# Identity products whose results nobody reads, in TensorE's gaps at the two ends of a gated delta-rule block

### Which function is being tuned?

```python
h = _layernorm(x) * (1 + ca) + sa
x = x + ga * attn(h)             # 16 key heads, 2 value heads each, width 128
h = _layernorm(x) * (1 + cb) + sb
x = x + gb * ffn(h)              # 8 experts, 2 chosen, and a shared one
# attn, for each head:
q, k, v = silu(conv4(h @ W_qkv)); q, k = rmsnorm(q), rmsnorm(k)
T = solve_triangular(eye + M, eye)        # M from k, beta and the gates
for chunk in sequence:                    # the state is carried on
    v_new = T @ (v_beta - ... @ state)
    out   = q @ state + attn @ v_new
    state = state * exp(g_last) + k.T @ v_new
out = (rmsnorm(out) * norm_w * silu(z)) @ W_out
```

### What does the change do?

Before six of TensorE's steps, and at four places around the second norm, TensorE issues products of the 128x128 identity with 512 columns of `hT`, in float32, into a PSUM bank that nobody reads before it is written anew. They wait for nothing of their own, and no engine waits for them. In the first head there are 14 ahead of `S`, 14 ahead of the first `K`, 2 ahead of the first half of `v1` and 14 ahead of the second-issued half of `v0`. In the last head there are 8 ahead of `O` and 2 ahead of `Y`; around the norm 4, 5, 5 and 4.

```diff
+WARM = {(0, ("S",)): 14, (0, ("K", 0)): 14, (0, ("P", "v1", 0)): 2, (0, ("P", "v0", 0)): 14, (HQK - 1, ("O",)): 8, (HQK - 1, ("Y",)): 2}
+WARM_NORM = {"residual": 4, "squares": 5, "diagonal": 5, "scaled": 4}
...
+        def keep_warm(count, bank, moving):
+            for _ in range(count):
+                nc.tensor.matmul(bank, ident, moving, start=True, stop=True)
+
-        def ln_pe(pe, s, blk, nblk, mean_w, src, xc_sq, diag, ps_mean, ps_var, ready, products=None):
+        def ln_pe(pe, s, blk, nblk, mean_w, src, xc_sq, diag, ps_mean, ps_var, ready, products=None,
+                  warm=lambda at: None):
...
+            warm("squares")
...
+            warm("diagonal")
...
                 def step(n, s):
                     kind = s[0]
+                    keep_warm(WARM.get((n, s), 0), (bk1 if n == 0 else bk0)[:], hT[:, 0, 0:BLK])
...
+
+                def warm(at):
+                    keep_warm(WARM_NORM[at], psB[:, 3], hT[:, 0, SEQ - BLK:])
+
+                warm("residual")
-                ln_pe(pe, s_ln2, OWN, 1, means, x3, xsq, diag, psA, psB, lambda n: pe.wait_ge(s_x1, KT))
+                ln_pe(pe, s_ln2, OWN, 1, means, x3, xsq, diag, psA, psB, lambda n: pe.wait_ge(s_x1, KT), warm=warm)
+                warm("scaled")
```

### Where does the old version spend its time?

One profiled execution on the slowest core, in us unless ns is written; L12 is line 12 of the kernel. 1 busy time (PEld: TensorE's weight loads), 2 busy tenths in 40 slices (PEclk: granted clock), 3 DMA queues, 4 the chain that ended last, 5 costly groups with the idle time before them and its releaser, 6 DMA issues. The chain is left out here.

```text
span 1041.0 us, 30502 instructions; the slowest of 8 cores (1029.3 to 1041.0 us)
## 1 busy us (share of the span) xinstructions
PE 908.5 (87%) x9552; PEld 706.2 (68%) x9552; DVE 787.7 (76%) x1835; ACT 680.4 (65%) x1450; POOL 480.9 (46%) x400
## 2 busy tenths in 40 slices
PE   6837688999999999999999999999999999876498
PEld 4624566777677777777777777767777777664376
DVE  3425788898889898989898987898989898742221
ACT  1323676777778787878787777777777786642131
POOL 4023545464546564646464645464656464210021
PEclk8657698999999999999999999999999999997689
DMA  5033241424233424242424242333332422200420
GB/s 166 1 56 88 21 113 17 120 22 129 22 93 58 95 57 113 38 106 45 125 26 128 24 127 24 90 62 89 62 99 53 112 40 68 42 14 8 127 105 11
DMA packets 233854, 72.83 MB, mean 70 GB/s; under 512 B 181065, under 2 KB 223049, under 8 KB 231652
## 3 DMA queue, kind: packets, MB, share of 16 engines
q1 hardware_dynamic: 233700, 70.88, 30.0%
HBM read 49.23 MB, written 21.63 MB: 68 GB/s over the span
## 5 line engine op out<-in xcount | busy, mean ns | idle before, releaser
L703 PE MATMUL pp<-hT,wq 128*128 128x512 f32 (+1 forms) x448 | 200.8, 580 | 10.6 <-ACT vT L944 8.1
L1169 DVE SCALAR_TENSOR_TENSOR vT<-raw_v,cw,vT 128x1024 f32<-128x1024 f32 x96 | 155.0, 1614 | 2.3 <-ACT vT L944 0.5
L1393 POOL TENSOR_TENSOR gb<-gb,col 128x1024 f32<-128x1024 f32 x32 | 73.3, 2290 | 170.4 <-DVE last_sum L1175 170.4
L703 PEld LDWEIGHTS pp<-hT,wq 128*128 128x128 f32 x448 | 85.3, 197 | 73.9 <-issue 69.3
L1404 POOL TENSOR_TENSOR N<-gb,N 128x512 f16<-128x512 f32 x64 | 81.9, 1291 | 66.8 <-ACT N L987 66.6
L1050 ACT ACTIVATE yl<-bk,slc 128x128 f32<-128x128 f32 x224 | 70.1, 367 | 64.5 <-PE bk L842 63.9
L803 PE MATMUL tb<-T_transposed,XI 128*128 128x64 f16 x2304 | 96.9, 195 | 4.5 <-issue 2.3
L769 PEld LDWEIGHTS pp<-T,N 128*128 128x128 f16 x2304 | 84.2, 100 | 16.8 <-issue 10.9
L769 PE MATMUL pp<-T,N 128*128 128x64 f16 x2304 | 89.0, 196 | 6.4 <-DMA T<-block_inverses 5.1
L1265 DVE SCALAR_TENSOR_TENSOR R<-bk,neg,vs 128x128 f32<-128x128 f32 x224 | 67.7, 344 | 33.7 <-PE bk L822 33.2
L803 PEld LDWEIGHTS tb<-T_transposed,XI 128*128 128x128 f16 x2304 | 82.0, 99 | 16.1 <-issue 15.5
(11 more groups left out here) (228 smaller groups left out, 2142.1 us busy)
## 6 DMA issues: line engine op xcount, KB each, us to landing
gb<-gate_rows SPq DMA_DIRECT2D x16, 1024.0 KB, 4.9
n_rows<-gb SPq DMA_DIRECT2D x64, 256.0 KB, 3.5
wq<-in_wqkv SPq DMA_DIRECT2D x16, 512.0 KB, 4.3
block_inverses<-WH SPq DMA_DIRECT2D x32, 128.0 KB, 1.8
wz<-in_wz SPq DMA_DIRECT2D x16, 256.0 KB, 5.3
wo<-in_wo SPq DMA_DIRECT2D x16, 256.0 KB, 3.0
NB<-n_rows SPq DMA_DIRECT2D x16, 128.0 KB, 3.3
T<-block_inverses SPq DMA_DIRECT2D x128, 16.0 KB, 2.6
```

The lines of the kernel that those rows point to most:

```text
L703: last = mm(ps[:, 0:at.stop - at.start], wq[n % 2][:, kt, co:co + HD], hT[:, kt, at], start=(kt == 0), stop=(kt == KT - 1))
L1169: v.scalar_tensor_tensor(x, raw[t][:, k:k + x.shape[1]], w, x, ALU.mult, ALU.add).then_inc(s_conv[t], 1)
L1393: g_.tensor_tensor(gb[:, us, :], gb[:, us, :], col[n % 3][:, 0, us].unsqueeze(2).to_broadcast([P, GU, P]), ALU.subtract).then_inc(s_sub, 1)
```

### What were the times without the change?

| | |
|---|---|
| time, median of 3 runs | 1044.4 us (1039.62 to 1073.26) |
| profiled execution | 1042.59 us; span of its slowest core 1041.0 us |
| spans of the eight cores | 1029.3 to 1041.0 us |
| TensorE matmul busy | 908.5 us (87%) |
| VectorE, ScalarE, GpSimd busy | 787.7, 680.4, 480.9 us |
| mean granted TensorE clock, slowest core | 0.928 |

### What was expected?

TensorE, in order, mostly waits for other engines where the change acts; fillers outlasting their gaps delay the steps behind. First head about +4 us, tail about 0 to +1; it named 1047 us, between 1038 and 1057.

### Faster or slower?

New time over old: 1.0097, so slower.

The changed kernel takes 1053.18 us (median of 8 runs) against 1044.45 us for the kernel before; the ratio is 1.0097, 95% interval 1.0062 to 1.0133. The loss is about 10 us (0.0097 x 1044.45). All ratios and mean spans here leave out runs in which the cores of one die took longer at a lower granted clock; such runs raise the median before, so the ratio is a little more than the quotient of the medians. The time goes by the slowest of eight cores; a steadier measure is the mean of their eight spans, 1033.7 us before (25 runs) and 1044.4 us with the change (8 runs), 10.7 more. In the profiled execution (1050.96 us) the spans of the cores run from 1035.8 to 1049.2 us.

The account below looks back on a forecast made before the run.

Parts of the forecast that it names:

- third block: First head, 14 fillers ahead of the second half of `v0`: costs 4 us and returns 2.
- Price of a filler, and overrun: First head: 0.86 us a product at full clock, 14 fillers about 12 to 15 us, each big block overrunning by 4 to 7.
- The sums start some 6.5 us later: First head, sums of squares: delayed some 6.5 us by the fillers ahead, but run in half their 3.5 us.
- Win back some 5 us: First head, after the back-transposes' delay: transposes, key products and projections win back some 5 us.
- some 3: First head, first solve level: at full clock it gives back some 3 us.
- Tail: 0 to +1 us: Last head and norm: +2.6 and +0.6 us, -1.9, about +1.4 four times, -0.9 four times, some -3 in expert products.
- The way to the other side: First head: slack before loads and solve absorbs delays, only halved durations remain, about 5 us; kernel at 1039 us; no chance given.

### Why the prediction had the sign right and the size wrong

Main cause: in the first head the unread identity products (fillers) ahead of the sums of squares and ahead of the back-transposes stand in TensorE's order one behind the other, and together they reach 9.0 us past the point at which the back-transposes used to start (34.25 us instead of 25.22 after the gate product, the 128x256 product with which the first head begins); about 1 us of it comes back later. Without the 14 fillers ahead of the back-transposes alone, the first head lost 0.7 instead of 8.0 us, no more than it varied with nothing changed in it, and the whole kernel took 0.9985 (0.9958 to 1.0013) of the time before instead of 1.0097; the mean span of the eight cores was then 1.9 us over before instead of 10.7. The tail's fillers account for another 2.8 us.

The prediction said 1047 us, 2.6 us slower; it was about 10 us slower, 1053.18 us, inside the range. Its own terms, +4 us in the first head and 0 to +1 in the tail, put the kernel at 1048 to 1049 us, so the point that it named lies below its own sum. The step that failed is the win-back in the first head: about 8 us were put down for shorter instructions, and about 1 came back. That error of 7 us was partly made good by two others: the delays were put 1 us too high, and the third block, 2 us net in the forecast, cost about 0.5.

- *Price of a filler, and overrun.* The price was right, the overrun for two of the three big blocks: the sums of squares came 5.5 us late, and the back-transposes 6.4 us with the first block left out. Fillers at full clock take 0.86 to 0.87 us (12.18 us for 14), a block that begins at the low clock 12.7 to 14.8 us for 14, and nothing overtakes them. The Trainium skill ("TensorE: Matmul & The Clock Gate", section "Part 2: What happens when you issue a matmul") says that matmuls stay in program order; this trace agrees: the sums of squares wait 5.5 us for unread products.

- *"The sums start some 6.5 us later", as a delay of its own.* The size was near (5.5), the reading wrong. With the fillers ahead of the back-transposes left out, the sums were still 5.3 us late, and the back-transposes started 25.5 us after the gate product, where they had been (25.2). The sums had slack: GpSimd reads them only after its work on the gate rows, which a DMA releases. The kernel before showed this already (VectorE and GpSimd, core 6):

```profile
70.85 0.17 DVE L1191 TENSOR_SCALAR sums<-pp 128x10 f32<-128x10 f32 x1
76.40 1.09 POOL L1397 TENSOR_SCALAR_AFFINE_SELECT gb<-gb 128x1024 f32<-128x1024 f32 x1 [0.19 <-POOL gb L1393]
77.46 1.98 POOL L1379 TENSOR_TENSOR norm<-sums,expo 128x10 f32<-128x10 f32 x1
79.54 1.29 DVE L1199 TENSOR_TENSOR ktok<-pp,norm 128x512 f32<-128x512 f32 x2 [8.52 <-POOL norm L1379]
```

The sums were ready at 71.02 us and taken at 77.46; on the eight cores they lay ready for 4.1 to 6.4 us. The lateness costs only because a second block begins when the first stretch ends: without the first block the first head still lost 5.5 us, without the second 0.7.

- *"Win back some 5 us" in transposes, key products and projections, and "some 3" in the first solve level.* This failed, and most of the missed size is here. From the back-transposes to the next projections 1.1 us came back, from the projections to the solve level nothing (+0.2), behind it 0.1. The instructions did become shorter (1.04 for 1.94 us, 1.95 for 3.75), but others then waited. The twelve projection products ahead of the third block took 9.74 us on every core, where they had taken 9.74 to 12.81 before, and the wait for ScalarE behind them grew in turn. With the change, the key products wait for VectorE, which evicts 16 blocks at 0.34 us each, and on five of the eight cores the solve level waits 0.35 to 2.80 us for its load (core 4):

```profile
92.64 0.46 PE L761 MATMUL pp<-kT 128*128 128x128 f32 x2 [1.72 <-DVE gb L1223]
...
120.05 0.86 PE L780 MATMUL pp<-T,N 128*128 128x64 f16 x24 [0.35 <-DMA T<-block_inverses]
```

- *Third block (14 fillers ahead of the second half of `v0`): costs 4 us, returns 2.* Wrong. It costs about half a microsecond net. Its gap was taken as the 8.11 us of one core; the eight cores had 7.9 to 12.0 before, 9.7 in the mean. With the change but without this block TensorE waits 9.7 to 11.9 us at the same place, 10.8 in the mean, for ScalarE's eviction of the bank that the half is written to. That eviction had itself moved with the back-transposes: behind them the half starts after 30.3 us before, 30.0 with the change and 28.9 without the block.

- *Tail: 0 to +1 us.* Measured +2.8. Ahead of the last transposes +2.5 against +2.6 forecast, right; with 4 fillers instead of 8 the stretch is back at 8.55 us (8.50 before). At the norm the three later blocks cost 1.7 us together, against 1.5 by the prediction's terms. Two terms were mis-sized. Ahead of the norm's first mean, part of the gap can't be filled: the fillers begin 1.12 us after the output projection, when TensorE has entered the program's next section, so that from the output projection to the mean 0.6 us were lost where a gain of about 0.5 was summed. And the first expert products with the router give back 2.3 us where 3.9 were summed; 1.05 us of the difference is a wait for ScalarE that the kernel before does not have there.

- *The way to the other side, "absorbed by slack", with the kernel at 1039 us.* It happens for two of the three big blocks, the one ahead of the sums of squares once the next block is gone, and the third; it was bound to fail for the one ahead of the back-transposes, whose gap (5.5 to 8.0 us, by core) is shorter than the block even at full clock (12.2 us).

### What carries over to other kernels?

Work put into an in-order engine's gap to keep its clock up must end before the gap does, and the gap is measured from the end of the real work to the moment when the last input is ready; two blocks in a row with no wait between them are one block. A faster instruction is worth what its consumer waits for it: here a halved clock in the first head was nearly free, since VectorE, ScalarE and transfers set the pace. Read the gap on every core: the one ahead of the back-transposes was 8.02 us on the core that was looked at and 5.5 on another. Try fewer fillers first: with 7 for 14 ahead of the back-transposes and 4 for 8 ahead of the last transposes, the loss fell from 1.0097 to 1.0011, which is no gain over the kernel before either.

### What did the hardware show that was not expected?

The clock fell while the profile counted TensorE as busy almost without a break. Windows of TensorE, core 4 of the changed kernel: length, busy time (records), granted clock, DMA share, GB/s.

```profile
68.00:70.70 2.70, 2.70 (x7) 1.00 0.52 218
70.70:72.40 1.70, 1.70 (x17) 1.00 0.00 0
72.40:74.00 1.60, 1.57 (x14) 1.00 0.00 0
74.00:76.00 2.00, 2.00 (x5) 0.52 0.05 12
76.00:78.00 2.00, 2.00 (x4) 0.63 0.00 0
78.00:80.00 2.00, 2.00 (x6) 1.00 0.00 0
```

After 13.9 us of fillers, most of them at the 2.4 GHz level, come the 128x1 sums of squares and 128x128 transposes, and the first fillers behind them are back at the 1.2 GHz level, for some 3 to 4 us. It is this that made 14 fillers ahead of the back-transposes take 13.88 us instead of 12.18 on this core and five others; on the remaining two they took 12.18. With 7 fillers they took 7.4 to 7.9 us on six cores and 6.17 on two. The Trainium skill ("TensorE: Matmul & The Clock Gate", section "Part 1: The HAM clock gate (the "warmup" mystery)") ties the lower level to a TensorE that is idle; here the profile counts it as busy for 7.97 of the 8.00 us ahead of 76.00. With the third block left out it happened on two cores of eight, in front of that block's place, so it is not certain to. Over these 24 cores it goes with the block ahead of the sums: where that had taken 13.22 to 14.28 us the clock fell behind it (14 cores), where it had taken 14.31 to 14.76 us, more of it at the low level, it did not (10 cores). The cause stays open.
